# A variance clamped on VectorE instead of ScalarE, and Square passes regrouped, in a two-layer grouped-norm convolution

## The chip, the cores and the metric

The kernel runs on one core of a Trainium2 chip. The metric is the device time of one execution in microseconds (us); shown are the median and the extremes of several runs. A profile is of one execution. Everything is float32 except a scratch tile.

## What is computed

The input x is 32 x 384 x 56 x 56. Two residual layers follow one another: x = x + conv0(gn(x)), then x = x + conv1(gn(x)). The parts of the reference that matter:

```
def _gn(v, G=32, eps=1e-5):
    B_, C_, H_, W_ = v.shape
    g = v.reshape(B_, G, C_ // G, H_, W_)
    m = jnp.mean(g, axis=(2, 3, 4), keepdims=True)
    s = jnp.var(g, axis=(2, 3, 4), keepdims=True)
    return ((g - m) / jnp.sqrt(s + eps)).reshape(v.shape)
...
x = x + _L0_conv_ref(_gn(x), L0_conv_pe, L0_conv_weight, L0_conv_bias)
x = x + _L1_conv_ref(_gn(x), L1_conv_k)
```

conv0 adds a positional term per channel and row, and then runs, for each channel, a circular filter of length 56 along the height. conv1 is a 3 x 3 filter of each channel with zero padding. A group of the norm is 12 channels of one image.

## The kernel before

**Units and phases.** A unit is 12 channels (one group of the norm) of 16 images; there are 64 units, two for each of 32 channel groups. A unit's input tile X holds image rows on the partitions, twice 56 in halves of 64, for even and odd columns. The program is an unrolled pipeline of phases v. In phase v layer 0's convolution runs on unit v, layer 1's on the units some 30 channels behind; the statistics of layer 0 are taken for unit v + 2 and closed for v + 1, those of layer 1 for v - 1. A phase has 12 steps i, one channel each. All orders are written out by hand, one program for each engine, and semaphores join them.

**TensorE** does in a step: the neighbour matmuls of channel q - 1 (L385), the centre matmul of channel q = n - 30 (L377), the far neighbours of q - 1 (L393), and layer 0's matmul of channel n (L410). Each is issued for both halves. Small matmuls sum the statistics over the partitions: at step 3 for layer 0 (L425, L427, L442, L445), at step 9 for layer 1 (L432 to L453); column sums and constant rows of the weights come at steps 9, 11 and 0 (L461, L464, L477). At step 6 the centre matmul begins a new unit of layer 1. The centre waits for the add of an earlier channel pair, since two PSUM tiles alternate.

**VectorE** adds conv results to X: L319 for layer 0 (one or two channels) and L328 for layer 1 (two channels, on even steps). Between these it runs bn_stats of some images of unit v + 2 and v + 1 (L275, parts of 1, 2, 3 and 3 images at steps 3, 6, 8 and at step 0 of the next phase), a sum of GAIN (L281), the variances (L287, L290 for layer 0 at step 3; L293 for layer 1 at step 9), and the reciprocals (L301, at steps 4 and 10). At step 3 the order is: add L319, L275 (it waits until the unit's whole input has landed), L287, L290; at step 4: add L328, reciprocal L301. In the first two units it also normalises five images (L308).

**ScalarE** takes sums of squares for layer 1 (L539, 16 Square passes, each followed by an accumulator read) and sums and squares of seven images for layer 0 (L535, L536); squares VectorE's means (L545), copies and squares the means (L558, L561), clamps the variance by Relu (L565) and takes its root (L567, Sqrt with eps as bias), and normalises two images (L574). In phases from 2 on the 16 Square passes stand in groups: four, then L545 for unit v + 1; four, then L558 and L561; four, then L565 and L567; four.

**GpSimd** multiplies SHIFT (L659) and normalises 14 images (L663) for each layer and unit; each series waits until one of three XN tiles is free. **SyncE** issues the loads and stores of X in six parts, and loads the weights. A part is loaded again two parts after its store was issued.

The variance is E(x^2) - mean^2, hence the clamp at 0. VAR is a tile of 128 x 16 in SBUF. `variance` (L283 to L293) ends in VAR with an increment of var_ready; `deviation` (L563 to L567) waits for that, writes the clamped value back into VAR, waits for itself through var_clamped and takes the root. MSQ for the next unit waits for var_ready too.

Of the kernel before, what the change touches and what calls it, by code (L numbers as in the profile page):

```python
# [35 lines left out]
EARLY_SPLIT = {(0, 0): (6, 11), (0, 1): (6, 11)}  # L36
ACT_NORM = NB - 11
ADDS = 8

ONE = H  # L40
OUT = H + 1
# [6 lines left out]
ALU = mybir.AluOpType  # L48
ACT = mybir.ActivationFunctionType
# [7 lines left out]
def residual_convs(nc, x_h, w0_h, w1_h, marks_h, out_h):  # L57
    with ExitStack() as ctx:
        def sb(name, shape, dtype=F32):
            return ctx.enter_context(nc.sbuf_tensor(name, shape, dtype))  # L60
# [4 lines left out]
        def sem(name):  # L65
            return ctx.enter_context(nc.semaphore(name))
# [11 lines left out]
        VAR = [sb(f"VAR{l}", [128, NB]) for l in range(2)]  # L78
# [34 lines left out]
        var_ready = [sem(f"var{l}_ready") for l in range(2)]  # L113
        var_clamped = [sem(f"var{l}_clamped") for l in range(2)]
# [31 lines left out]
        def exists(u):  # L146
            return 0 <= u < UNITS

        def rows_group(v):
            return v // 2 + 1 if v % 2 == 0 and 0 <= v // 2 + 1 < NGROUP else None  # L150
# [26 lines left out]
        def _(sp):  # L177
# [35 lines left out]
            def move_gain(u):  # L213
                sp.wait_ge(x1_done, ADDS * (u + 1))
                if u >= 1:
                    sp.wait_ge(gain_summed, u)
                sp.dma_start(GAIN[:].rearrange("c b v -> c (b v)"),
                             X[u % NX][ONE:SIDE + ONE + 1:SIDE].rearrange("p c b v -> p c (b v)")).then_inc(gain_moved, 16)
# [43 lines left out]
        def _(dve):  # L262
# [21 lines left out]
            def variance(l, u):  # L284
                dve.wait_ge(msq_ready[l], u + 1)
                if l == 0:
                    nc.vector.scalar_tensor_tensor(out=PSQ[:], in0=total0[:, :, 2], scalar=-1.0 / HALF, in1=MSQ[0][:],  # L287
                                                   op0=ALU.mult, op1=ALU.subtract).then_inc(part_ready, 1)
                    dve.wait_ge(part_ready, u + 1)
                    nc.vector.scalar_tensor_tensor(out=VAR[0][:], in0=total0[:, :, 0], scalar=-1.0 / HALF, in1=PSQ[:],  # L290
                                                   op0=ALU.mult, op1=ALU.add).then_inc(var_ready[0], 1)
                else:
                    nc.vector.scalar_tensor_tensor(out=VAR[1][:], in0=total1[:, :, 0], scalar=-1.0 / HALF, in1=MSQ[1][:],  # L293
                                                   op0=ALU.mult, op1=ALU.subtract).then_inc(var_ready[1], 1)

            def scale(l, u):
                dve.wait_ge(std_ready[l], u + 1)
                if u >= 2:
                    dve.wait_ge(xn_pool[l], u - 1)
                    dve.wait_ge(xn_act[l], u - 1)  # L300
                nc.vector.reciprocal(SCALE[l][u % 2][:], STD[l][:]).then_inc(scale_ready[l], 1)  # L301
# [210 lines left out]
        def _(act):  # L512
            images_read, skipped = [0], []

            def skip():
                if len(skipped) >= 4:
                    act.wait_ge(act_images, skipped[-4])
                skipped.append(images_read[0])
                return SKIP[:, (len(skipped) - 1) % 4]

            def statistics(l, u, images):
                for b in images:
                    images_read[0] += 1
                    if b == 0:
                        if l == 0:
                            act.wait_ge(x_loaded[u % NX], 16 * PARTS * (u // NX + 1))
                        else:
                            act.wait_ge(x1_done, ADDS * (u + 1))
                        if u >= 2:
                            for s in range(2):  # L530
                                act.wait_ge(sums_done[l][s], u - 1)
                    x = X[u % NX][:, :, b, :]
                    if l == 0:
                        st = ST0[u % 2]
                        nc.scalar.activation(skip(), x, ACT.Square, accum_out=st[:, b, 0, 0:1])  # L535
                        nc.scalar.activation(skip(), x, ACT.Copy, scale=1.0 / HALF,  # L536
                                             accum_out=st[:, b, 0, 1:2]).then_inc(act_images, 1)
                    else:
                        nc.scalar.activation(skip(), x, ACT.Square, accum_out=ST1[u % 2][:, b:b + 1]  # L539
                                             ).then_inc(act_images, 1)  # L540

            def squares(u):
                st = ST0[u % 2][:, stat_images(0, u):]
                act.wait_ge(dve_stats, u + 1)
                nc.scalar.activation(st[:, :, :, 0], st[:, :, :, 1], ACT.Square, scale=float(HALF) ** 0.5  # L545
                                     ).then_inc(squares_done, 1)
# [14 lines left out]
                nc.scalar.activation(MSQ[l][:], means[l], ACT.Square).then_inc(msq_ready[l], 1)  # L561

            def deviation(l, u):  # L563
                act.wait_ge(var_ready[l], u + 1)
                nc.scalar.activation(VAR[l][:], VAR[l][:], ACT.Relu).then_inc(var_clamped[l], 1)  # L565
                act.wait_ge(var_clamped[l], u + 1)
                nc.scalar.activation(STD[l][:], VAR[l][:], ACT.Sqrt, bias=TINY).then_inc(std_ready[l], 1)  # L567

            def normalise(l, u):
                act.wait_ge(shift_ready[l], u + 1)  # L570
                wait_buffer(act, l, u)
                for b in range(split(l, u)[1], NB):
                    at = b - NB + ACT_NORM
                    last = nc.scalar.activation(normalised(l, u)[:, :, b, :], X[u % NX][:, :, b, :], ACT.Identity,  # L574
                                                bias=SHIFT[l][u % 2][:, at:at + 1],
                                                scale=SCALE[l][u % 2][:, b:b + 1])
                last.then_inc(xn_act[l], 1)
# [8 lines left out]
            def copy_rows(g):  # L586
                for s in range(2):
                    act.wait_ge(rows_done[s], g + 1)
                if g >= 1:
                    act.wait_ge(rows_placed[(g - 1) % 2], 64 * ((g - 1) // 2 + 1))  # L590
                nc.scalar.activation(ROWS[:].rearrange("p c i -> p (c i)"), sums[:, CONST:ROWS_END], ACT.Copy
                                     ).then_inc(rows_copied, 1)
# [14 lines left out]
            for v in PHASES:  # L607
                if exists(v - 2):
                    normalise(1, v - 2)
                if v > 0 and rows_group(v - 1) is not None:  # L610
                    copy_rows(rows_group(v - 1))
                if v < EARLY and exists(v + 1):
                    squares(v + 1)
                    mean(0, v + 1)
                    deviation(0, v + 1)
                    normalise(0, v + 1)
                if exists(v - 1):
                    statistics(1, v - 1, range(0, 4))
                if v >= EARLY and exists(v + 1):
                    squares(v + 1)  # L620
                if exists(v - 1):
                    statistics(1, v - 1, range(4, 8))
                if v >= EARLY and exists(v + 1):
                    mean(0, v + 1)
                if exists(v - 1):
                    statistics(1, v - 1, range(8, 12))
                if v >= EARLY and exists(v + 1):
                    deviation(0, v + 1)
                if exists(v - 1):
                    statistics(1, v - 1, range(12, 16))  # L630
                if 0 <= v < EARLY and rows_group(v) is not None:
                    copy_columns(rows_group(v))
                if v < EARLY and exists(v - 1):
                    mean(1, v - 1)
                    deviation(1, v - 1)
                if exists(v + 2):
                    statistics(0, v + 2, range(0, min(5, stat_images(0, v + 2))))
                if v >= EARLY and rows_group(v) is not None:
                    copy_columns(rows_group(v))
                if v >= EARLY and exists(v - 1):  # L640
                    mean(1, v - 1)
                if v >= EARLY and exists(v + 1):
                    normalise(0, v + 1)
                if v >= EARLY and exists(v - 1):
                    deviation(1, v - 1)
                if exists(v + 2):
                    statistics(0, v + 2, range(5, stat_images(0, v + 2)))
# [84 lines left out]
```

## Time and profile before

| | |
|---|---|
| median of 3 runs | 1303.46 us (1303.13 to 1307.39) |
| the profiled execution's own time | 1307.42 us |
| its span, first to last instruction | 1305.6 us |
| granted TensorE clock, mean | 0.995 |
| TensorE busy | 1261.4 us (97% of the span) |
| VectorE busy | 1146.1 us (88%) |
| ScalarE busy | 1142.8 us (88%) |
| GpSimd busy | 1096.1 us (84%) |
| bytes moved by DMA | 402.74 MB |
| chain that ended last | TensorE 88%, DMA 5%, VectorE 4%, ScalarE 1% |

Busy time is the union of an engine's instructions and says nothing of which engine sets the end. The chain is followed back from the last instruction to what released each one. The printed start and length of neighbouring instructions of one engine may overlap, since the engines are pipelined; so what an instruction costs its engine is best read from one start to the next.

### The profile page before, as it was taken

The numbers are of one execution on the slowest core, as the hardware profiler recorded it, in microseconds if no ns is written. First come the engines' busy times: TensorE is split into PE (matmuls) and PEld (weight loads), VectorE is DVE, ScalarE is ACT, GpSimd is POOL, SyncE is SP. The second block draws the span as 40 slices with busy tenths as digits, with TensorE's granted clock in tenths as the row PEclk, the third lists the DMA queues.
The fourth block names the chain that finished last, engine by engine and source line by source line (L and its number), as shares of the span: only waits on it lengthen the run. The fifth ranks groups of instructions, "written<-read, shape, count | busy, mean of one in ns | idle before, by whom it ended". The sixth has DMA issues, their size and how long they took to land.

```text
span 1305.6 us, 42473 instructions
## 1 busy us (share of the span) xinstructions
PE 1261.4 (97%) x15104; PEld 751.3 (58%) x15104; DVE 1146.1 (88%) x1889; ACT 1142.8 (88%) x4676; POOL 1096.1 (84%) x1910
## 2 busy tenths in 40 slices
PE   3699999999999999999999999999999999999998
PEld 1245665655665565665565556556555656656665
DVE  6689998998998998999899999999999999989853
ACT  4589999999999999999999999999999999999740
POOL 1489889888988988988898898898889889889942
PEclk9899999999999999999999999999999999999999
DMA  9369999999999999999999999999999999998533
GB/s 370 143 217 326 322 318 324 335 338 318 327 318 327 334 333 323 329 322 328 324 327 334 328 332 318 333 316 339 337 331 325 317 334 327 329 328 315 190 144 156
DMA packets 123363, 402.74 MB, mean 308 GB/s; under 512 B 14992, under 2 KB 16656, under 8 KB 123152
## 3 DMA queue, kind: packets, MB, share of 16 engines
q1 hardware_dynamic: 123104, 400.02, 87.1%
q8 instruction: 120, 1.97, 0.6%
q14 instruction: 91, 0.75, 0.2%
q10 hardware_dynamic: 48, 0.01, 0.0%
HBM read 220.88 MB, written 176.16 MB: 304 GB/s over the span
## 4 chain that ended last, share of the span: by engine, by line
PE 88%; DMA 5%; DVE 4%; issue 1%; ACT 1%; SPq 1%; POOL 0%; DVEq 0%; POOLq 0%
PE conv L385 24%; PE conv L410 20%; PE conv L393 20%; PE conv L377 20%; DMA X<-x 4%; DVE ST L275 1%; DVE X L328 1%; DVE X L319 1%; PE sums L477 1%; DMA W<-w 1%; ACT SKIP L539 1%; SPq L180 0%; PE sums L427 0%; PE sums L445 0%; PE sums L425 0%
## 5 line engine op out<-in xcount | busy, mean ns | idle before, releaser
L663 POOL TENSOR_SCALAR XN<-X,NEG,SCALE 128x336 f32<-128x336 f32 x1776 | 1074.7, 634 | 69.1 <-PE conv L393 68.7
L385 PE MATMUL conv<-XN,W 64*56 64x448 f32 x3072 | 741.0, 540 | 0.0
L410 PE MATMUL conv<-XN,W 64*57 64x448 f32 x3072 | 727.9, 544 | 11.6 <-POOL XN L663 6.1
L377 PE MATMUL conv<-XN,W 64*56 64x448 f32 x3072 | 724.2, 540 | 2.5 <-DVE X L328 1.9
L393 PE MATMUL conv<-XN,W 64*56 64x432 f32 x3072 | 715.5, 527 | 0.0
L328 DVE TENSOR_TENSOR X<-conv,X 128x896 f32<-128x896 f32 x384 | 418.3, 1089 | 87.5 <-PE conv L393 81.1
L539 ACT ACTIVATE SKIP<-X 128x336 bf16<-128x336 f32 x1024 | 478.1, 470 | 0.0
L319 DVE TENSOR_TENSOR X<-conv,X 128x448 f32<-128x448 f32 (+1 forms) x512 | 429.6, 847 | 28.2 <-PE conv L410 21.1
L385 PEld LDWEIGHTS conv<-XN,W 64*56 64x56 f32 x3072 | 231.8, 127 | 115.2 <-issue 26.9
L393 PEld LDWEIGHTS conv<-XN,W 64*56 64x56 f32 x3072 | 233.1, 126 | 100.3 <-issue 25.3
L275 DVE BATCH_NORM_STATS2 ST<-X 128x6 f32<-128x336 f32 x593 | 265.9, 496 | 20.8 <-DMA X<-x 20.8
L410 PEld LDWEIGHTS conv<-XN,W 64*57 64x57 f32 x3072 | 211.5, 129 | 108.9 <-issue 74.6
L377 PEld LDWEIGHTS conv<-XN,W 64*56 64x56 f32 x3072 | 201.3, 126 | 81.9 <-issue 56.9
L535 ACT ACTIVATE SKIP<-X 128x336 bf16<-128x336 f32 x431 | 201.7, 468 | 4.3 <-DMA X<-x 4.3
L536 ACT ACTIVATE SKIP<-X 128x336 bf16<-128x336 f32 x431 | 201.6, 468 | 0.0
L539 ACT ACTIVATION_READ_ACCUMULATOR SKIP<-X 128x1 f32 x1024 | 194.1, 190 | 0.0
L574 ACT ACTIVATE XN<-X,SHIFT,SCALE 128x336 f32<-128x336 f32 x262 | 159.4, 658 | 9.5 <-POOL SHIFT L659 7.9
L659 POOL TENSOR_TENSOR SHIFT<-NEG,SCALE 128x2 f32<-128x2 f32 (+1 forms) x128 | 26.0, 203 | 115.6 <-DVE SCALE L301 106.1
L536 ACT ACTIVATION_READ_ACCUMULATOR SKIP<-X 128x1 f32 x431 | 80.7, 187 | 0.0
L535 ACT ACTIVATION_READ_ACCUMULATOR SKIP<-X 128x1 f32 x431 | 80.7, 187 | 0.0
L558 ACT ACTIVATE NEG<-sums 128x16 f32<-128x16 f32 x128 | 22.9, 179 | 42.4 <-PE sums L450 27.5
L545 ACT ACTIVATE ST<-ST 128x18 f32<-128x18 f32 (+1 forms) x64 | 15.0, 235 | 38.3 <-DVE ST L275 38.3
(44 smaller groups left out, 579.5 us busy)
## 6 DMA issues: line engine op xcount, KB each, us to landing
X<-x SPq DMA_DIRECT2D x384, 448.0 KB, 5.6
out<-X SPq DMA_DIRECT2D x384, 448.0 KB, 4.4
W<-w SPq DMA_DIRECT2D x32, 1008.0 KB, 8.8
W<-w SPq DMA_DIRECT2D x32, 354.0 KB, 6.7
GAIN<-X SPq DMA_DIRECT2D x64, 42.0 KB
W<-ROWS SPq DMA_DIRECT2D x124, 1.3 KB
MARKS<-marks SPq DMA_DIRECT2D x1, 86.0 KB, 2.0
W<-ROWS ACTq DMA_DIRECT2D x4, 1.3 KB
```

Source lines behind the costliest of these rows:

```text
L275: last = nc.vector.bn_stats(ST0[u % 2][:, b].rearrange("p a s -> p (a s)"), X[u % NX][:, :, b, :])
L319: nc.vector.tensor_tensor(x, conv0[:, n % 3 + 1 - channels:n % 3 + 1, 0:N], x, ALU.add).then_inc(x1_done, 1)
L328: nc.vector.tensor_tensor(x, conv1[pair % 2][:, :, 0:N], x, ALU.add).then_inc(x2_done, 1)
L377: nc.tensor.matmul(conv1[q // 2 % 2][LIVE[s], q % 2, 0:N], W1[u // 2 % 2][PART[s], c, 1, :], normalised(1, u)[PART[s], c].rearrange("p b v ...
L385: nc.tensor.matmul(conv1[q // 2 % 2][LIVE[s], q % 2, 0:N], W1[u // 2 % 2][PART[1 - s], c, 2 - 2 * s, :], normalised(1, u)[PART[1 - s], c]. ...
L393: nc.tensor.matmul(bank[:, :, 1 - s:V - s], W1[u // 2 % 2][PART[1 - s], c, 2 * s, :], normalised(1, u)[PART[1 - s], c, :, s:V - 1 + s], st ...
L410: nc.tensor.matmul(conv0[WIDE[s], n % 3, 0:N], W0[u // 2 % 2][PART[s], c, 1:OUT + 1], normalised(0, u)[PART[s], c].rearrange("p b v -> p ( ...
L535: nc.scalar.activation(skip(), x, ACT.Square, accum_out=st[:, b, 0, 0:1])
L536: nc.scalar.activation(skip(), x, ACT.Copy, scale=1.0 / HALF, accum_out=st[:, b, 0, 1:2]).then_inc(act_images, 1)
L539: nc.scalar.activation(skip(), x, ACT.Square, accum_out=ST1[u % 2][:, b:b + 1]).then_inc(act_images, 1)
L574: last = nc.scalar.activation(normalised(l, u)[:, :, b, :], X[u % NX][:, :, b, :], ACT.Identity, bias=SHIFT[l][u % 2][:, at:at + 1], scale ...
L663: last = nc.gpsimd.tensor_scalar(normalised(l, u)[:, :, b, :], X[u % NX][:, :, b, :], negative_mean(l, u)[:, b:b + 1], SCALE[l][u % 2][:, ...
```

## The change

The clamp of layer 0's variance leaves ScalarE. VectorE does it right after the variance, by scalar_tensor_tensor: max(max(VAR, 0.0), VAR), in place, after a wait for var_ready. Layer 1 keeps Relu. The Square passes of layer 1, in phases from 2 on, stand in groups of 3, 4, 4 and 5 in place of 4, 4, 4 and 4; what stands between the groups is the same. In earlier phases the groups follow each other directly.

```
+CLAMPED = (0,)
...
                     nc.vector.scalar_tensor_tensor(out=VAR[0][:], in0=total0[:, :, 0], scalar=-1.0 / HALF, in1=PSQ[:],
                                                    op0=ALU.mult, op1=ALU.add).then_inc(var_ready[0], 1)
+                    if 0 in CLAMPED:
+                        clamp(0, u)
...
+            def clamp(l, u):
+                dve.wait_ge(var_ready[l], u + 1)
+                nc.vector.scalar_tensor_tensor(out=VAR[l][:], in0=VAR[l][:], scalar=0.0, in1=VAR[l][:],
+                                               op0=ALU.max, op1=ALU.max).then_inc(var_clamped[l], 1)
...
             def deviation(l, u):
-                act.wait_ge(var_ready[l], u + 1)
-                nc.scalar.activation(VAR[l][:], VAR[l][:], ACT.Relu).then_inc(var_clamped[l], 1)
+                if l not in CLAMPED:
+                    act.wait_ge(var_ready[l], u + 1)
+                    nc.scalar.activation(VAR[l][:], VAR[l][:], ACT.Relu).then_inc(var_clamped[l], 1)
                 act.wait_ge(var_clamped[l], u + 1)
...
-                    statistics(1, v - 1, range(0, 4))
+                    statistics(1, v - 1, range(0, 3))
...
-                    statistics(1, v - 1, range(4, 8))
+                    statistics(1, v - 1, range(3, 7))
...
-                    statistics(1, v - 1, range(8, 12))
+                    statistics(1, v - 1, range(7, 11))
...
-                    statistics(1, v - 1, range(12, 16))
+                    statistics(1, v - 1, range(11, 16))
```

## Rows read from the trace of the kernel before

**Rows 1.** Windows: stretch, length, busy of each engine, clock, DMA; then the page's groups.

```profile
400.00:500.00 100.00, 100.00 (x1216) 59.26 (x1210) 92.37 (x153) 94.03 (x388) 88.33 (x155) 1.00 0.94 326
...
L539 ACT ACTIVATE SKIP<-X 128x336 bf16<-128x336 f32 x1024 | 478.1, 470 | 0.0
```

**Rows 2.** Waits between 120 and 1220 us: total, times, longest.

```profile
ACT ST L545 <- DVE ST L275: 30.0, 57, 0.6
...
PEld conv L377 <- DVE X L328: 18.1, 83, 0.3
...
DVE ST L275 <- DMA X<-x: 12.0, 16, 1.3
```

**Rows 3.** Timeline of VectorE around step 4, four phases: start, length, idle before.

```profile
591.96 0.17 DVE L290 SCALAR_TENSOR_TENSOR VAR<-sums,PSQ 128x16 f32<-128x16 f32 x1
592.09 1.09 DVE L328 TENSOR_TENSOR X<-conv,X 128x896 f32<-128x896 f32 x1
...
610.70 0.17 DVE L290 SCALAR_TENSOR_TENSOR VAR<-sums,PSQ 128x16 f32<-128x16 f32 x1
611.06 1.09 DVE L328 TENSOR_TENSOR X<-conv,X 128x896 f32<-128x896 f32 x1 [0.18 <-PE conv L393]
...
630.54 0.51 DVE L275 BATCH_NORM_STATS2 ST<-X 128x6 f32<-128x336 f32 x1 [0.97 <-DMA X<-x]
630.96 0.16 DVE L287 SCALAR_TENSOR_TENSOR PSQ<-sums,MSQ 128x16 f32<-128x16 f32 x1
631.16 0.17 DVE L290 SCALAR_TENSOR_TENSOR VAR<-sums,PSQ 128x16 f32<-128x16 f32 x1
631.25 1.08 DVE L328 TENSOR_TENSOR X<-conv,X 128x896 f32<-128x896 f32 x1
...
649.55 0.17 DVE L290 SCALAR_TENSOR_TENSOR VAR<-sums,PSQ 128x16 f32<-128x16 f32 x1
649.86 1.09 DVE L328 TENSOR_TENSOR X<-conv,X 128x896 f32<-128x896 f32 x1
```

**Rows 4.** Timelines of TensorE and its weight loads, odd phase 29: steps 6 and 12.

```profile
593.32 0.59 PE L377 MATMUL conv<-XN,W 64*56 64x448 f32 x2
...
602.97 0.13 PEld L377 LDWEIGHTS conv<-XN,W 64*56 64x56 f32 x2 [0.29 <-DVE X L328]
```

**Rows 5.** Timeline of VectorE, other phases.

```profile
572.58 0.17 DVE L290 SCALAR_TENSOR_TENSOR VAR<-sums,PSQ 128x16 f32<-128x16 f32 x1
...
669.60 0.51 DVE L275 BATCH_NORM_STATS2 ST<-X 128x6 f32<-128x336 f32 x1 [1.23 <-DMA X<-x]
...
688.60 0.17 DVE L290 SCALAR_TENSOR_TENSOR VAR<-sums,PSQ 128x16 f32<-128x16 f32 x1
```

**Rows 6.** Timeline of ScalarE at the clamp of phase 30.

```profile
611.66 0.21 ACT L565 ACTIVATE VAR<-VAR 128x16 f32<-128x16 f32 x1
611.90 0.31 ACT L567 ACTIVATE STD<-VAR,MARKS 128x16 f32<-128x16 f32 x1
```

**Rows 7.** VectorE and GpSimd side by side in unit 0: a group alone, then timelines.

```profile
L308 DVE TENSOR_SCALAR XN<-X,NEG,SCALE 128x336 f32<-128x336 f32 x1 | 0.5, 454 | 0.0
...
20.78 0.82 DVE L308 TENSOR_SCALAR XN<-X,NEG,SCALE 128x336 f32<-128x336 f32 x2
...
22.70 0.75 DVE L308 TENSOR_SCALAR XN<-X,NEG,SCALE 128x336 f32<-128x336 f32 x1
23.38 2.95 DVE L275 BATCH_NORM_STATS2 ST<-X 128x6 f32<-128x336 f32 x7
...
22.58 0.69 POOL L663 TENSOR_SCALAR XN<-X,NEG,SCALE 128x336 f32<-128x336 f32 x1
```

**Rows 8.** Timeline of GpSimd at the clamp's place in phases 29, 30 and 32.

```profile
591.76 0.65 POOL L663 TENSOR_SCALAR XN<-X,NEG,SCALE 128x336 f32<-128x336 f32 x1
...
610.31 1.25 POOL L663 TENSOR_SCALAR XN<-X,NEG,SCALE 128x336 f32<-128x336 f32 x2
...
649.52 0.66 POOL L663 TENSOR_SCALAR XN<-X,NEG,SCALE 128x336 f32<-128x336 f32 x1
```

More of the change, by code:

```diff
@@ L294, in variance @@
                                                    op0=ALU.mult, op1=ALU.subtract).then_inc(var_ready[1], 1)
+                    if 1 in CLAMPED:
+                        clamp(1, u)
+            def clamp(l, u):
+                dve.wait_ge(var_ready[l], u + 1)
+                nc.vector.scalar_tensor_tensor(out=VAR[l][:], in0=VAR[l][:], scalar=0.0, in1=VAR[l][:],
+                                               op0=ALU.max, op1=ALU.max).then_inc(var_clamped[l], 1)
             def scale(l, u):
```

## The prediction

> **What bounds the kernel now.** I read the page first, then the windows, the waits of the steady stretch, and the timelines of VectorE, TensorE, ScalarE and GpSimd around the place of the edit. TensorE is busy 100.00 of 100 us in a steady window [rows 1]. So only what stops TensorE, or fills the start, costs time; VectorE at 92 of 100 and ScalarE at 94 of 100 [rows 1] are close behind and count only through their order. The time that all is summed against is the profiled execution, 1307.42 us on a span of 1305.6; the median, 1303.46, lies 4.0 below it.
>
> The waits tell where TensorE touches the others [rows 2]: its loads of L377 wait 83 times for VectorE's add of L328. VectorE itself waits 16 times (12.0 us) for an input that has not landed. A phase (one unit) has 12 steps of one channel. Around step 4 VectorE does, in this order: one bn_stats (L275, needs the input), L287, L290 (the variance), then the add L328, which step 6's centre matmul (L377) needs. There are three kinds of phase [rows 3]:
> - Even phases: VAR at 610.70, the add at 611.06 after 0.18 idle: it waits for TensorE, so VectorE has a little room. After a late odd phase it is 649.55 and 649.86. I count 13 phases of the first kind (0.36 from start to start) and 14 of the second (0.31) between 130 and 1210 us.
> - Odd phases with the input in time: VAR at 591.96, the add at 592.09, back to back.
> - Odd phases with a late input: bn_stats at 630.54 after 0.97 idle, VAR at 631.16, the add at 631.25.
>
> In each, the add ends 0.15 before the centre that it releases: 592.09 + 1.09 against 593.32 [rows 3, 4], and so in all 56 that I compared. Any delay of this add therefore reaches TensorE. Whether it is lost depends on what follows. In odd phases the centre of the next phase's first channel stands idle again (0.29 in the loads at 602.97 [rows 4]), so a small delay is made up there. The variances of even phases show by how much: 572.58, 610.70, 649.55, 688.60 [rows 3, 5], which is 38.12 around an odd phase without a wait, 38.85 around one with 0.97, and 39.05 around one with 1.23 [rows 5]. A wait costs itself less about 0.25 to 0.30. In even phases the matmuls after step 6 run without such a gap, so there I take a delay as lost whole.
>
> **The change, part by part.**
> 1. *Relu leaves ScalarE.* 64 of 128 go, at 0.21 each, 13.4 us of ScalarE; from start to start it is 0.24 (611.66 to 611.90 [rows 6]). Nobody waits for it: Sqrt starts 1.2 after the variance here, and VectorE's reciprocal stands behind the add, which ends at 612.15 [rows 3]. Worth 0. Only in the first three units is the variance itself what the chain waits for; there Relu's 0.24 gives way to the clamp's 0.20 (below): 0.1 in all.
> 2. *The Square groups.* Three passes instead of four before L545. A pass takes 0.47 [rows 1]. But L545 waits for VectorE's statistics in 57 of 57 steady phases, 0.5 on average (30.0 / 57 [rows 2]); one pass fewer makes it wait 0.47 more, not start sooner. All 16 passes end later by 0.47 - 0.24 = 0.23. They are taken by TensorE's sums at step 9, some three steps after their end, and ScalarE makes up the 0.23 at its next wait before L545. Worth 0. No DMA and no queue is moved by it.
> 3. *The clamp enters VectorE*, behind a wait for VAR. L287 to L290 is the same pair (two small operations, the second waiting for the first): 0.20 (630.96 to 631.16 [rows 3]). From it to the add I take the 0.09 of 631.16 to 631.25. Queued behind it: the add of L328, then the reciprocal, and L319.
>    - Late odd phases: 13 waits of 0.50 to 1.30 (two are shown [rows 3, 5]), each lost beyond 0.3 already, so 0.20 more each: 2.6. The three smaller waits (0.34, 0.18, 0.16) give 0.4. Together 3.0.
>    - Odd phases in time: the add comes about 0.16 later, inside the 0.25 to 0.30. Worth 0.
>    - Even phases: 0.20 + 0.09 = 0.29 stays under 0.31 and 0.36. Worth 0 by this alone. The cover is 0.02 to 0.07; gone, every further hundredth costs 0.3 us over 28 phases.
> 4. *The clamp beside GpSimd.* It is the first VectorE instruction here that reads two tensor operands from SBUF. The trace has no such one, so I bound it. L275 reads one from SBUF beside GpSimd and keeps its pace: 2.95 for seven, 0.41 apart. L308 is slowed: 0.454 alone, 0.75 beside L663 [rows 7]. Alone, two of it take 0.82, so they are 0.37 apart for the same 336 elements, faster than L275 [rows 7]: I read that as more than one stream, as the clamp has, so L308 is the nearest row. The delayed L308 runs from 22.70 to 23.45; less its own 0.454 it got through at 23.00, 0.42 after L663's start at 22.58 [rows 7]. So GpSimd holds it off for 0.42 from its start, of some 0.60 from start to start (two in 1.25, of 0.65 each [rows 8]). The bounds are 0 and 0.43 a phase. Where the clamp falls, from VAR + 0.20 [rows 3, 8]:
>    - Even, after an odd phase in time: clamp 610.90, GpSimd's next at 610.91 (the second of two from 610.31). A tie; behind it the clamp starts at 611.33 and the add at 611.42, 0.36 late. 13 x 0.36 = 4.7. I take three in four as behind: 3.5.
>    - Even, after a late one: clamp 649.75, GpSimd since 649.52, free at 649.94: 0.19 of wait, the add at 650.03, 0.17 late. 14 x 0.17 = 2.4.
>    - Odd in time: clamp 592.16, GpSimd since 591.76, free at 592.18 [rows 8]: 0.02, still absorbed.
>    - Odd and late: in its timeline GpSimd's 14 have ended before the clamp's place in nine of the 13, and in the rest it is past its 0.42. Nothing to add.
>
> Sum for the profiled execution: 3.0 + 3.5 + 2.4 - 0.1 = 8.8. An execution at the median has fewer late loads, hence less of the 3.0 and 2.4 and more of the 0.36: with half of them about 1.5 + 1.2 + 20 x 0.36 x 0.75 = 8.1. I take 8.5: 1303.5 + 8.5 = 1312.0.
>
> A rule bears on point 4. The Trainium skill (SBUF — State Buffer, Who interferes with whom) says that a VectorE instruction with two SBUF inputs contends with a GpSimd instruction that reads SBUF, and that the one that comes second is blocked for the whole of the other. The slowed L308 agrees for its own form (0.75 against 0.454 [rows 7]); no row here shows it for two tensor inputs. Held to the printed end of L663 instead of 0.42 in, the wait at 649.75 would be 0.43 instead of 0.19, and the sum for those 14 phases 5.7 instead of 2.4.
>
> **The rivals.**
> - *No contention* (the clamp behaves as L275, or VAR, named twice, is read once). For it: 16 elements, and every VectorE operation but L308 is unslowed. Against: point 4. Only point 3 is left: 3.0 in the profiled execution, some 1.5 to 2 at the median: 1305.3.
> - *Every phase pays.* Wait plus clamp of 0.6 or more everywhere, because GpSimd's next instruction gets in first or because the tie always falls badly and odd phases leave their 0.3 of cover: 28 x 0.6 in even phases and 28 x 0.3 in odd ones is 25; half of that is 1316.
> - *Faster: the late loads are given back.* In the profiled execution the 13 long waits (12.0 less 0.7 for the three small ones [rows 2]) lose 11.3 - 13 x 0.3 = 7.4 us, of which the median has perhaps half. If a stretch of even phases by some tenths lets the DMA queues (0.94 busy [rows 1]) drain before the last part of an odd unit is asked for, these waits shrink. It decides where the drain exceeds the stretch. Against: the last part's issue moves with TensorE, and even phases' inputs are in time already. Full price: 1303.5 - 4 = 1299.5.
> - *The edit does less than it says:* the groups only move ScalarE's idle time (part 2). That is in the sum.
>
> **How the numbers follow.** Contention as summed: 0.52, all but 0.02 of it slower. No contention: 0.34, of which 0.31 stays within 0.3% (3.9 us, about what a measurement of this kernel can tell from no change) and 0.03 goes beyond. Every phase pays: 0.08, slower. Loads given back: 0.06, faster. Slower 0.61, same 0.33, faster 0.06. The range takes in most of the no-contention case and the upper bound of point 4: 1303.8 to 1317. The likeliest case's own range is 1308 to 1316.
>
> **What would show it.** L565 has 64 instructions, VectorE 62 to 64 more of some 0.16 at the clamp's line; ScalarE some 13 us less busy, its wait before L545 up by about 0.46 a phase. In even phases, the clamp starts 0.4 or more after VAR in many, and the add of L328 shows no idle time before it; the pair of even variances is 38.3 to 38.5 apart where no input was late. If clamps start 0.20 after VAR throughout, contention is refuted and the time is near 1305. If the odd phases' gap at the next phase's first centre remains full while they lose time, my absorption is wrong. L545 starting earlier against TensorE would refute part 2.

## The result, and the profile after

The changed kernel takes 1316.13 us (median of 6 runs, 1311.51 to 1318.13), the kernel before, run beside it, 1304.71. The ratio, taken from the means of the runs, is 1.0083 (95% interval 1.0063 to 1.0103): slower by 0.8%, where 0.65% was forecast. The profiled execution took 1315.52 us on a span of 1313.7, 8.1 more than the span before.

The page's busy time of each engine. Line numbers have moved: L565 Relu is L576, L567 is L578, L545 is L555, L328 is L338, L290 is L291, L377 is L387, L663 is L674. The clamp is L303.

```profile
PE 1271.7 (97%) x15104; PEld 760.1 (58%) x15104; DVE 1166.8 (89%) x1953; ACT 1127.7 (86%) x4612; POOL 1094.9 (83%) x1910
```

ScalarE lost 64 instructions and 15 us, VectorE gained 64 and 21 us, where 64 operations at 0.17, the length of the variance L290 [rows 3], would be 11. The clamp's group among all groups of instructions, and then the view of its line alone (least, median and longest in ns, first and last start):

```profile
L303 DVE SCALAR_TENSOR_TENSOR VAR<-VAR 128x16 f32<-128x16 f32 x64 | 31.0, 484 | 2.2
```

```profile
L303 DVE SCALAR_TENSOR_TENSOR VAR<-VAR x64: 174/619/649, 19.7 to 1232.7; 128x16 f32<-128x16 f32 x64
```

The same operation takes 174 ns at its shortest and 649 at its longest. The timeline of VectorE, to be read beside [rows 3]: first a phase with a long wait for its input (515), then the variance of the even phase 28, the odd phase 29 and the even phase 30:

```profile
514.86 0.51 DVE L276 BATCH_NORM_STATS2 ST<-X 128x6 f32<-128x336 f32 x1 [0.57 <-DMA X<-x]
515.29 0.16 DVE L288 SCALAR_TENSOR_TENSOR PSQ<-sums,MSQ 128x16 f32<-128x16 f32 x1
515.48 0.17 DVE L291 SCALAR_TENSOR_TENSOR VAR<-sums,PSQ 128x16 f32<-128x16 f32 x1
515.69 0.17 DVE L303 SCALAR_TENSOR_TENSOR VAR<-VAR 128x16 f32<-128x16 f32 x1
515.78 1.08 DVE L338 TENSOR_TENSOR X<-conv,X 128x896 f32<-128x896 f32 x1
...
572.93 0.17 DVE L291 SCALAR_TENSOR_TENSOR VAR<-sums,PSQ 128x16 f32<-128x16 f32 x1
...
592.72 0.17 DVE L291 SCALAR_TENSOR_TENSOR VAR<-sums,PSQ 128x16 f32<-128x16 f32 x1
592.93 0.62 DVE L303 SCALAR_TENSOR_TENSOR VAR<-VAR 128x16 f32<-128x16 f32 x1
593.48 1.08 DVE L338 TENSOR_TENSOR X<-conv,X 128x896 f32<-128x896 f32 x1
...
611.77 0.17 DVE L291 SCALAR_TENSOR_TENSOR VAR<-sums,PSQ 128x16 f32<-128x16 f32 x1
611.98 0.64 DVE L303 SCALAR_TENSOR_TENSOR VAR<-VAR 128x16 f32<-128x16 f32 x1
612.54 1.08 DVE L338 TENSOR_TENSOR X<-conv,X 128x896 f32<-128x896 f32 x1
```

The clamp starts 0.21 after the variance each time, so its wait shows in its length, not in its start. The add follows the variance by 0.76 in odd and 0.77 in even phases, against 0.13 and 0.36 before [rows 3]. In the phase at 515 GpSimd had ended its series when the clamp came, and the clamp took 0.17. The timeline of GpSimd in phases 29 and 30; inside each phase, one series runs until about the clamp's place and then pauses:

```profile
592.31 1.22 POOL L674 TENSOR_SCALAR XN<-X,NEG,SCALE 128x336 f32<-128x336 f32 x2
...
611.74 0.62 POOL L674 TENSOR_SCALAR XN<-X,NEG,SCALE 128x336 f32<-128x336 f32 x1
...
612.34 0.62 POOL L674 TENSOR_SCALAR XN<-X,NEG,SCALE 128x336 f32<-128x336 f32 x1
```

The variances of even phases are now 38.84 apart (572.93 to 611.77) around an odd phase without a wait for input, against 38.12 before [rows 3, 5]. By the starts of layer 0's matmuls, the even phase's period went from 19.09 to 19.54, the odd one's from 19.04 to 19.30. Over phases 5 to 61 I sum, above 19.09 and 19.04: even phases 0.3 before and 10.0 after, odd phases 8.0 before and 7.3 after; together +9.1 us. The start is 1.0 shorter, the end the same: 8.1, the whole difference of the spans. In the odd phases two things trade places: the kernel before lost its 8.0 to late inputs, and here 19 odd periods of 19.30 or a little more make up some 5 of the 7.3. The late inputs are nearly gone, as the waits between 120 and 1220 us show, to be read beside [rows 2]:

```profile
ACT ST L555 <- DVE ST L276: 59.5, 57, 1.4
...
PEld conv L387 <- DVE X L338: 7.7, 38, 0.3
...
DVE ST L276 <- DMA X<-x: 1.4, 4, 0.6
```

### The profile page after: what moved, and what is told of

Same layout as the page of the kernel before. It is cut to its first block, busy times and chain, and to the rows that moved or that the text cites. A ratio compares the mean times of both kernels' runs of the same rounds, so it can differ in the third digit from the quotient of the medians.

```text
span 1313.7 us, 42473 instructions
## 1 busy us (share of the span) xinstructions
PE 1271.7 (97%) x15104; PEld 760.1 (58%) x15104; DVE 1166.8 (89%) x1953; ACT 1127.7 (86%) x4612; POOL 1094.9 (83%) x1910
## 4 chain that ended last, share of the span: by engine, by line
PE 95%; DMA 1%; DVE 1%; SPq 1%; ACT 1%; POOL 0%; issue 0%; DVEq 0%; POOLq 0%
PE conv L395 26%; PE conv L420 22%; PE conv L387 22%; PE conv L403 21%; PE sums L487 1%; DMA X<-x 1%; DMA W<-w 1%; SPq L181 1%; ACT SKIP L549 1%; DVE X L329 1%; PE sums L437 0%; PE sums L455 0%; DVE ST L276 0%; POOL XN L674 0%; PE sums L435 0%; PE sums L460 0%
## 5 line engine op out<-in xcount | busy, mean ns | idle before, releaser
L674 POOL TENSOR_SCALAR XN<-X,NEG,SCALE 128x336 f32<-128x336 f32 x1776 | 1072.2, 622 | 65.5 <-PE conv L403 60.7
L387 PE MATMUL conv<-XN,W 64*56 64x448 f32 x3072 | 724.3, 540 | 0.9 <-POOL XN L674 0.9
L338 DVE TENSOR_TENSOR X<-conv,X 128x896 f32<-128x896 f32 x384 | 418.1, 1089 | 85.7 <-PE conv L403 77.5
L403 PEld LDWEIGHTS conv<-XN,W 64*56 64x56 f32 x3072 | 241.2, 126 | 92.6 <-issue 29.1
L395 PEld LDWEIGHTS conv<-XN,W 64*56 64x56 f32 x3072 | 231.7, 126 | 101.7 <-PE conv L387 27.2
L387 PEld LDWEIGHTS conv<-XN,W 64*56 64x56 f32 x3072 | 204.8, 126 | 88.2 <-issue 72.3
L545 ACT ACTIVATE SKIP<-X 128x336 bf16<-128x336 f32 x431 | 202.8, 470 | 4.1 <-DMA X<-x 4.1
L545 ACT ACTIVATION_READ_ACCUMULATOR SKIP<-X 128x1 f32 x431 | 81.8, 190 | 0.0
L555 ACT ACTIVATE ST<-ST 128x18 f32<-128x18 f32 (+1 forms) x64 | 14.9, 232 | 69.4 <-DVE ST L276 69.4
```

The source lines that it names most:

```text
L338: nc.vector.tensor_tensor(x, conv1[pair % 2][:, :, 0:N], x, ALU.add).then_inc(x2_done, 1)
L387: nc.tensor.matmul(conv1[q // 2 % 2][LIVE[s], q % 2, 0:N], W1[u // 2 % 2][PART[s], c, 1, :], normalised(1, u)[PART[s], c].rearrange("p b v ...
L395: nc.tensor.matmul(conv1[q // 2 % 2][LIVE[s], q % 2, 0:N], W1[u // 2 % 2][PART[1 - s], c, 2 - 2 * s, :], normalised(1, u)[PART[1 - s], c]. ...
L403: nc.tensor.matmul(bank[:, :, 1 - s:V - s], W1[u // 2 % 2][PART[1 - s], c, 2 * s, :], normalised(1, u)[PART[1 - s], c, :, s:V - 1 + s], st ...
L674: last = nc.gpsimd.tensor_scalar(normalised(l, u)[:, :, b, :], X[u % NX][:, :, b, :], negative_mean(l, u)[:, b:b + 1], SCALE[l][u % 2][:, ...
```

## The experiments

Two theories at first. Theory 1: the clamp stands still beside GpSimd's running instruction, and the add and the centre of step 6 stand behind it. Theory 2: any VectorE operation behind a wait at this place costs this much, or the loss comes by ScalarE's groups or its root. Ratios are to the kernel before, run beside each, with 95% intervals. The runs were made in four sets: the result; the next four below, on one chip; the one-operand form, the plain delay, the clamp behind the add and the changed kernel again, on another; the rest on a third.

**The clamp's second operand from PSUM.**

```
-  nc.vector.scalar_tensor_tensor(out=VAR[l][:], in0=VAR[l][:], scalar=0.0, in1=VAR[l][:],
+  nc.vector.scalar_tensor_tensor(out=VAR[l][:], in0=VAR[l][:], scalar=0.0, in1=total0[:, :, 0],
...
-  pe.wait_ge(rows_copied if l == 2 else var_ready[l], u + 1)
+  pe.wait_ge(rows_copied if l == 2 else var_clamped[l] if l in CLAMPED else var_ready[l], u + 1)
```

> The clamp keeps its engine, place, size and operation, but its second operand is the first column of the sums in PSUM, which is never above 0, so the result is the same; one operand is left in SBUF. TensorE's next sums wait for the clamp instead of the variance. Theory 1 (the clamp is held up by GpSimd's reads because it reads two operands from SBUF): the clamp takes about 0.17 us everywhere instead of up to 0.65, the even periods fall back from 19.53 to 19.09, and the time is within 0.3% of the kernel before, at most 3 us above it. Theory 2 (any operation behind a wait between variance and add costs this much, whatever it reads): even periods stay near 19.5 and the time stays 0.6% or more above.

Measured: 1306.27 us, ratio 1.0011 (1.0000 to 1.0021). The line's own row (least, median, longest) and VectorE's timeline in an even phase:

```profile
L303 DVE SCALAR_TENSOR_TENSOR VAR<-VAR,sums x64: 170/170/173, 19.4 to 1219.9; 128x16 f32<-128x16 f32 x64
```

```profile
607.97 0.17 DVE L291 SCALAR_TENSOR_TENSOR VAR<-sums,PSQ 128x16 f32<-128x16 f32 x1
608.17 0.17 DVE L303 SCALAR_TENSOR_TENSOR VAR<-VAR,sums 128x16 f32<-128x16 f32 x1
608.28 1.09 DVE L338 TENSOR_TENSOR X<-conv,X 128x896 f32<-128x896 f32 x1
```

All 64 clamps take 170 to 173 ns, beside the same GpSimd work: the one at 608.17 comes 0.22 behind the start of a GpSimd instruction, about where the changed kernel's clamp was held (0.24). The even period is back at 19.09. Same place, same wait, same engine: theory 2 falls. What is left, 0.0 to 0.2% by its interval, fits the plain 0.20 of part 3.

**The groups alone, and the clamp alone.** The first is the kernel before with ranges of 3, 4, 4 and 5, the second the changed kernel with ranges of four.

> The kernel before with the Square groups 3, 4, 4 and 5 alone, Relu on ScalarE. Theory: the squaring of the means waits for VectorE's statistics about 0.47 longer in each phase and nothing else moves; ratio 1.000, within 0.003. A rival: ScalarE, late by 0.47 a phase with Relu kept, delays the root, the reciprocal or the sums of layer 1, and the kernel is 0.3% or more slower, so that part of the 0.83% belongs to the groups.

Measured: 1.0002 (0.9990 to 1.0014); the waits before the squaring of means went from 30.0 us to 56.0. As expected, the groups only move ScalarE's idle time.

> The changed kernel with the groups back at 4, 4, 4 and 4. Theory: as the changed kernel, ratio 1.006 to 1.010, clamps of up to 0.65 us. Rival (groups at fault): near 1.000.

Measured: 1.0104 (1.0084 to 1.0125), clamps of 174 to 966 ns, the ratio just above the expected 1.010 and the longest clamp well above 0.65. The clamp alone has the whole loss.

**The operation without its role.** The kernel before, Relu included, and one operation more at the clamp's place:

```
+  dve.wait_ge(var_ready[0], u + 1)
+  nc.vector.scalar_tensor_tensor(out=SPARE[:], in0=PSQ[:], scalar=0.0, in1=PSQ[:],
+                                 op0=ALU.max, op1=ALU.max)
```

> The kernel before (Relu on ScalarE, old groups) with one more VectorE operation at the clamp's place: the same scalar-tensor maximum of the same size, both operands PSQ in SBUF, into a spare tile that nobody reads, behind a wait for the variance. Theory 1: it takes up to 0.65 us like the clamp and delays the add the same way: ratio 1.006 to 1.010, even periods near 19.5. Rival (the cost comes through ScalarE's side, the root that now waits for VectorE): ratio near 1.001.

Measured: 1.0116 (1.0098 to 1.0134). Its group:

```profile
L294 DVE SCALAR_TENSOR_TENSOR SPARE<-PSQ 128x16 f32<-128x16 f32 x64 | 30.8, 481 | 2.2
```

The loss is above the expected 1.006 to 1.010, but within the interval of the clamp alone in the same set (1.0104). A result that nobody reads costs as much, and each takes 481 ns on average as the clamp does (484). So neither ScalarE nor the root that waits for VectorE has a part.

**One operand only.**

```
-  nc.vector.scalar_tensor_tensor(out=VAR[l][:], in0=VAR[l][:], scalar=0.0, in1=VAR[l][:],
-                                 op0=ALU.max, op1=ALU.max).then_inc(var_clamped[l], 1)
+  nc.vector.tensor_scalar(VAR[l][:], VAR[l][:], 0.0, 0.0, ALU.max, ALU.max).then_inc(var_clamped[l], 1)
```

> The changed kernel with the clamp as a tensor-scalar maximum: one tensor operand in SBUF, two constants, result in SBUF. If only the second tensor operand makes the clamp wait: 0.17 us or less each, ratio 0.999 to 1.003, as with the operand from PSUM. If this form is held up as L308 is (0.45 alone, 0.75 beside GpSimd), whatever its size: up to 0.6 us each, ratio 1.006 to 1.012.

Measured: 1.0143 (1.0129 to 1.0157), and the line's row:

```profile
L303 DVE TENSOR_SCALAR VAR<-VAR x64: 174/674/1072, 19.4 to 1238.2; 128x16 f32<-128x16 f32 x64
```

So a second tensor operand is not what it takes. The tensor-scalar form from SBUF to SBUF is held up at 16 elements per partition as L308 was at 336 [rows 7]. The ratio is above the expected 1.012. The changed kernel was run again in the same set:

> The changed kernel once more, beside the others on the same chip: 1.006 to 1.010. If the run with the old groups (1.0104) and this one differ by less than their intervals, the groups are worth nothing beside the held clamp; a ratio of 1.008 or less again would leave room for 0.2% by the groups.

Measured: 1323.05 us, 1.0145 (1.0130 to 1.0160), the same as the one-operand form beside it. It lies above the expected 1.010 and above the first measurement's interval (1.0063 to 1.0103): the size of the loss differs between sets of runs, and as the later three sets ran on three different chips, set and chip cannot be told apart. Its profile has even periods of 19.62 and clamps of 0.66 to 0.73 in most phases, and up to 1.006. The engines meet elsewhere in it: in most even phases the clamp comes some 0.19 behind a GpSimd start instead of 0.24, and waits up to 0.56. The comparison with the old groups (1.0104), which was in another set, therefore says nothing of the groups.

**GpSimd silent when the clamp comes.**

```
-  for b in range(split(l, u)[0]):
+  for b in range(split(l, u)[0] - (4 if l == 1 else 0)):
       last = nc.gpsimd.tensor_scalar(...
```

> The changed kernel, clamp untouched, but GpSimd leaves out the last 4 of the 14 images that it normalises for layer 1 in each unit (they hold what an earlier series left there), so that it has ended its series some 2.4 us earlier and stands still when the clamp comes. Theory (the clamp waits for GpSimd's running instruction): the clamp takes 0.17 to 0.18 us in every phase and the ratio is 0.998 to 1.003. Rival (the clamp is long for a reason of its own, its operands or its wait): it stays at 0.6 us and the ratio at 1.008 or more.

> The kernel before with the same 4 images left out on GpSimd: the control for the run beside it. GpSimd is not the bound in steady phases, so 0.995 to 1.001; the two runs should then differ by at most 0.3%, the clamp's own 0.20 us.

Both kernels leave out the last 4 of GpSimd's 14 images of layer 1, so their output is not the reference's; only their time is read. Measured: the changed kernel 1.0012 (0.9996 to 1.0027), the control 0.9995 (0.9980 to 1.0009). The clamp's row, and GpSimd's series in phase 30:

```profile
L303 DVE SCALAR_TENSOR_TENSOR VAR<-VAR x64: 174/174/177, 19.6 to 1225.5; 128x16 f32<-128x16 f32 x64
```

```profile
603.83 6.04 POOL L674 TENSOR_SCALAR XN<-X,NEG,SCALE 128x336 f32<-128x336 f32 x10
```

The unchanged two-operand clamp takes 174 to 177 ns in all 64 units, once GpSimd's series (here until 609.87) has ended before it (variance at 611.07). With the operand from PSUM above, this shows the cause from both sides: it takes GpSimd at work, and a clamp with all its operands in SBUF. (Whether it is GpSimd's reads or its writes that hold the clamp, no run here separates.) The two kernels differ by 0.17%, where at most 0.3% was expected for the clamp's own 0.20 us.

**A plain delay, without GpSimd.** The clamp with its operand from PSUM, twice in a row, each behind a wait for the one before:

```
+  nc.vector.scalar_tensor_tensor(out=VAR[l][:], in0=VAR[l][:], scalar=0.0, in1=total0[:, :, 0],
+                                 op0=ALU.max, op1=ALU.max).then_inc(var_twice, 1)
+  dve.wait_ge(var_twice, u + 1)
```

> The clamp with its second operand from PSUM, done twice in a row, each behind a wait for the one before. It prices a plain delay of the add without GpSimd in it. By the periods: variance to add 0.20 + 0.20 + 0.09 = 0.5 against 0.31 to 0.36 in even phases, so 0.15 lost in each of 28, and in odd ones 0.4 late less the 0.3 that they make up, 0.1 in each: some 7 us, ratio 1.004 to 1.007. If a delay of the add were free up to GpSimd's or ScalarE's needs: 1.001.

Measured: 1.0051 (1.0036 to 1.0067). VectorE in an even phase:

```profile
611.69 0.17 DVE L292 SCALAR_TENSOR_TENSOR VAR<-sums,PSQ 128x16 f32<-128x16 f32 x1
611.90 0.17 DVE L304 SCALAR_TENSOR_TENSOR VAR<-VAR,sums 128x16 f32<-128x16 f32 x1
612.11 0.17 DVE L307 SCALAR_TENSOR_TENSOR VAR<-VAR,sums 128x16 f32<-128x16 f32 x1
612.20 1.08 DVE L342 TENSOR_TENSOR X<-conv,X 128x896 f32<-128x896 f32 x1
```

The add comes 0.51 after the variance. The even period is 19.27, that is 0.18 more for an add 0.15 later. The odd one is 19.05 to 19.17 in 15 of 29 phases, for an add 0.38 later (0.51 against 0.13); the other 14 are longer than 19.25. The way of reckoning holds: a delay of this add is lost beyond its cover in even phases, and in odd ones most of the first 0.37 or so is made up.

**The clamp behind the add.**

```
-                    if 0 in CLAMPED:
-                        clamp(0, u)
...
                     if i == 4 and exists(v + 1):
+                        clamp(0, v + 1)
                         scale(0, v + 1)
```

> The changed kernel with the same two-operand clamp moved one place on: behind the add of step 4, in front of the reciprocal. Theory 1 with the add as the place of the loss: the clamp is still held up by GpSimd where it runs beside it, but the add and the centre of step 6 no longer stand behind it; even periods back near 19.09, ratio 0.999 to 1.003. The root and the reciprocal come later (VectorE stands idle some 0.5 us before the reciprocal), which the add of layer 0 behind it can take, since its taker comes 0.8 us later. Rival (VectorE as a whole is the bound, or the late reciprocal holds GpSimd's normalisation): ratio 1.005 or more.

Measured: 1303.72 us, 0.9993 (0.9982 to 1.0005). The waits between 120 and 1220 us, the clamp's row, and the clamp of phase 30 with GpSimd's last instruction before its pause:

```profile
ACT STD L577 <- DVE VAR L301: 33.7, 57, 1.9
...
DVE SCALE L309 <- ACT STD L577: 21.3, 57, 0.4
```

```profile
L301 DVE SCALAR_TENSOR_TENSOR VAR<-VAR x64: 163/167/1019, 19.9 to 1220.3; 128x16 f32<-128x16 f32 x64
```

```profile
608.30 0.18 DVE L301 SCALAR_TENSOR_TENSOR VAR<-VAR 128x16 f32<-128x16 f32 x1
...
607.82 0.65 POOL L673 TENSOR_SCALAR XN<-X,NEG,SCALE 128x336 f32<-128x336 f32 x1
```

The loss is gone, though VectorE now stands idle 0.37 before each reciprocal. The median clamp takes only 167 ns, so my account was half right: it is not that the hold became harmless behind the add, it hardly occurs there. The clamp now comes 0.42 or more behind the start of GpSimd's last instruction before its pause in every phase from 3 on, and in nearly all odd ones after its end; here it comes 0.48 behind. Only one clamp was long (1019 ns, in phase 2, 0.24 behind a start with another instruction to follow). This run does not tell how much a hold in that place would cost.

> The clamp behind the add, as in the run before, but with the Square groups 4, 4, 4 and 4. If the groups are worth nothing: 0.998 to 1.001, as with the new groups (0.9993). If the 3, 4, 4, 5 grouping helps once the root waits for VectorE: 1.002 or more.

Measured: 0.9996 (0.9984 to 1.0008). Groups and place are the same to within the measurement; no version tried is faster than the kernel before.

**The late inputs.**

> The kernel before once more, one look. Its first profile had 12.0 us of waits for late inputs in steady phases, the profile of the changed kernel 1.4. If the change gives late loads back, this one is near 12 again, with periods of up to 20 us in odd phases. If the amount differs from execution to execution, it may be anything from 2 to 12, and the time follows it.

Measured: 1306.01 us in one run, 7.9 us of waits for late inputs in 10 waits. The amount differs between executions. In the nine profiles in which the add is not held up it was 3.2, 4.4, 5.2, 5.4, 7.4, 7.9, 8.1, 9.4 and 12.0 us, in the five with it 1.4, 2.3, 2.5, 2.7 and 3.4. That fits some of the waits being given back when TensorE is slowed, but with one profile of most versions it is not shown.

## Why the prediction came out right, and where its steps missed

- *The forecast and its mechanism* hold: slower, by GpSimd holding up the clamp, with the add of step 4 and TensorE's centre behind it. 8.5 us forecast, 0.83% or some 11 us measured in the first set, 1.45% in the third. The upper end, 1317, would have been passed in the third.
- *That the number is so near is in part luck.* For the profiled pair the sum was 8.8 and the spans differ by 8.1, but the terms are others: even phases 9.7 instead of 5.9, held clamps in odd phases some 5 instead of 0, the late inputs with what the clamp adds to them 5.6 less (8.0 before, some 2.4 after) instead of 3.0 more, and the start 1.0 less. The holds cost some 15 us, more than twice what I gave them, and fewer late inputs hid it.
- *The nearest rival* was that every phase pays, 1316 at a chance of 0.08, where 1316.13 was measured. Its description, a clamp of 0.6 or more in most phases and odd phases that leave their cover, is nearer to what the trace shows than my likeliest case; its full price of 25 us is not: the held even phases lose 0.45 and not 0.6.
- *Parts 1 and 2* (Relu gone, groups): 0 and 0, as measured (1.0002 for the groups). The start gained 1.0 in this pair of profiles instead of 0.1, for a reason that no run here looks for.
- *Part 3*: clamp 0.21 behind the variance against 0.20. Its late-input term of 3.0 was reckoned from a profile with 12.0 us of such waits, more than any of the others had. In the changed kernel's profile only 1.4 us of such waits were left. The plain cost is 0.11% with the operand from PSUM (1.4 us, interval 0 to 2.7).
- *Part 4, even phases*: mis-sized, by the length of the hold. I took 13 phases as a tie of the clamp with a GpSimd start at 0.36 with three in four behind, and 14 as a clamp 0.23 into an instruction at 0.17. The tie hardly occurred. In 18 of 28 even phases the clamp came 0.24 to 0.25 behind a start, the place of my second kind, and there it waited some 0.47 instead of 0.19; the period lost 0.45. 22 of 28 even periods lie above 19.4. The term measured 9.7 us (0.3 to 10.0) instead of 5.9. The wait of 0.43 that I gave as the other reckoning, to the printed end of L663, was nearer here.
- *Part 4, odd phases*: the step that failed outright. I had the clamp arrive 0.02 before GpSimd let go. But each even phase's delay moves the place where the clamp meets GpSimd's series. In the new rhythm the odd clamp comes at 592.93, 0.02 behind GpSimd's start at 592.91 (the second of two from 592.31), and waits 0.45. The add is then 0.63 later than before, and the odd period pays 0.26 of it in 19 of 29 phases, some 5 us where I had 0. The absorption itself was about right: 0.63 less 0.26 is 0.37, against 0.25 to 0.30.
- *The hold of 0.42*: in odd phases the clamp got through at 592.93 + 0.62 - 0.17 = 593.38, 0.47 after GpSimd's start, with a pause of GpSimd to follow. In even phases it was 612.45, 0.71 after the start at 611.74 and 0.11 after the next at 612.34. The even phases 34 and 14 of the same trace show two more cases:

```profile
689.96 0.35 DVE L303 SCALAR_TENSOR_TENSOR VAR<-VAR 128x16 f32<-128x16 f32 x1
...
689.67 0.62 POOL L674 TENSOR_SCALAR XN<-X,NEG,SCALE 128x336 f32<-128x336 f32 x1
...
302.28 0.18 DVE L303 SCALAR_TENSOR_TENSOR VAR<-VAR 128x16 f32<-128x16 f32 x1
...
302.24 1.23 POOL L674 TENSOR_SCALAR XN<-X,NEG,SCALE 128x336 f32<-128x336 f32 x2
```

A clamp that comes 0.29 behind a start (phase 34) gets in at 0.47, though another instruction follows at once; one that comes 0.24 behind with another to follow misses that place. And one that comes 0.04 behind is not held at all, beside a running instruction; in phases 6, 7 and 14 to 17 clamps 0.04 to 0.12 behind a start took 174 to 191 ns. So a running GpSimd instruction is needed for the hold, but it does not always hold. What decides, and why a clamp that has missed its place gets in shortly after the next start and not before, stays open.

- *The reason that I gave* for ranking L308 as the nearest row was that more than one stream is read from SBUF. The one-operand form fits it only if that form too reads in more than one stream. The Trainium skill (SBUF — State Buffer, Who interferes with whom) has both cases, two SBUF inputs as well as tensor_scalar in its two-port modes; the runs agree with both (1.0083 to 1.0145, and 1.0143), and with a PSUM input as free of it (170 ns). The length of the hold that the prediction took from there, the whole of the other instruction, does not come out: a held clamp got in 0.47 or 0.71 after a start, with 0.60 from start to start, and the clamp of phase 14 was not held. Here the measurements decide.
- *What would show it*: two signs missed. I said that clamps starting 0.20 after the variance throughout would refute contention. They do start so, and are held all the same; the wait is inside the printed length. And the variances of even phases are 38.84 apart where I gave 38.3 to 38.5, since the odd phase between them pays too. The other signs held: ScalarE 15 us less busy, no idle time before the add, the wait before the squaring of means up by 0.52 a phase (30.0 to 59.5 us in 57).

The rival of late loads given back cannot be excluded as a part (above), but it did not decide. That of no contention is refuted for this form (ratio 1.0083, clamps of up to 649 ns), and is what the form with an operand from PSUM does.

## What to carry to other kernels

Before a small operation is moved to VectorE beside a busy GpSimd, ask from where its operands come: 16 elements per partition cost 0.17 us with one operand from PSUM and up to 0.65 (in other sets 1.0) with all of them in SBUF, and the difference lands on whatever stands next in VectorE's order. Move such an operation to where GpSimd's series has ended or is about to; here that was behind the add that TensorE waits for, and it cost nothing measurable (0.9993). That a held operation would be harmless there was not shown. And a delay changes where the engines meet in the next phase, so a wait counted at the old meeting points is only a first guess. A forecast that comes out near can still have its terms wrong: compare term by term before it is trusted for the next change.

## What was not expected of the hardware

- A hold shows as the length of the held instruction, not as idle time before it: 174 to 649 ns for one form, with a start always 0.21 behind its releaser. A view of waits does not show it.
- The same program lost 0.83% in one set of runs and 1.45% in another. The held clamps of even phases were mostly 0.64 long in the first profile and up to 0.73 in the later one, with the clamp coming 0.24 and 0.19 behind GpSimd's start. The length of GpSimd's instructions does not account for it: between 605 and 1200 us it was 621 ns on average in the first profile and 638 in the later one, but 635 in the kernel before, and their starts lie 602 to 604 ns apart (median) in every profile.
- A clamp could overlap a running GpSimd instruction without being held: 176 ns when it came 0.04 us behind the start (phase 14), 0.62 us when it came 0.02 behind (phase 29).
- A tensor-scalar operation of 16 elements per partition is held up as one of 336 is: 674 ns at the median and 1072 at the longest, against 174 alone.
